# Moving first-pass score chunks of one half of the heads into the MLP steps of a transformer kernel

**Profiler page.** How to read it: one execution, slowest core, us unless ns; L and a number is a source line. 1 busy time by engine, 2 the same in 40 slices (tenths; PEclk the granted TensorE clock), 3 DMA queues, 4 the chain that set the end, 5 groups by cost and what they waited for, 6 DMA issues and landing times.

```text
span 1627.2 us, 30836 instructions
## 1 busy us (share of the span) xinstructions
PE 1245.8 (77%) x10950; PEld 894.7 (55%) x10950; DVE 1273.5 (78%) x2498; ACT 959.8 (59%) x1739; POOL 438.8 (27%) x638
## 2 busy tenths in 40 slices
PE   3588787788777787687787787878868878877774
PEld 2246565555555565555555556556646556565454
DVE  6789769869769868868968958967976986986875
ACT  5366566566557557556656646656646656664641
POOL 6311421421322312312412412222132142132324
PEclk8689899899899799989989979979979998988886
DMA  3333303304303203212121230230430330320000
GB/s 71 94 68 91 67 2 69 68 1 91 69 1 69 60 9 80 47 33 49 27 63 42 51 68 12 59 68 1 90 69 1 70 68 1 91 63 1 2 30 26
DMA packets 62339, 78.93 MB, mean 49 GB/s; under 512 B 10248, under 2 KB 49176, under 8 KB 57308
## 3 DMA queue, kind: packets, MB, share of 16 engines
q1 hardware_dynamic: 62176, 76.79, 21.2%
HBM read 11.36 MB, written 2.10 MB: 8 GB/s over the span
## 4 chain that ended last, share of the span: by engine, by line
PE 45%; DVE 30%; ACT 9%; issue 9%; DMA 5%; SPq 1%; POOL 0%; DVEq 0%; ACTq 0%; POOLq 0%
DVE plo L1512 9%; PE sums L766 6%; PE s L873 6%; DVE mx L1493 6%; PE s L730 5%; PE s L749 5%; PE work L883 5%; DMA km<-xn 4%; ACT probs L1025 3%; PE sums L760 3%; DVE stats L1357 2%; PE work L817 2%; PE work L845 2%; DVE hid L1466 2%; PE work L640 2%
## 5 line engine op out<-in xcount | busy, mean ns | idle before, releaser
L1025 ACT ACTIVATE probs<-s 128x512 f32<-128x512 f32 (+1 forms) x768 | 436.2, 575 | 385.2 <-PE s L749 368.3
L1512 DVE TENSOR_TENSOR plo<-probs 128x512 bf16<-128x512 f32 (+1 forms) x768 | 543.7, 725 | 115.3 <-ACT probs L1025 96.9
L1493 DVE TENSOR_REDUCE mx<-s 128x1 f32<-128x512 f32 (+3 forms) x600 | 346.5, 593 | 137.4 <-PE s L730 132.2
L749 PE MATMUL s<-qs,ks 128*128 128x128 f16 (+4 forms) x1584 | 304.9, 279 | 67.9 <-ACT probs L1025 35.0
L730 PE MATMUL s<-km,xq 68*128 68x128 f16 (+5 forms) x1584 | 230.2, 253 | 94.6 <-DVE mx L1493 71.3
L766 PE MATMUL sums<-probs,vbw 128*128 128x128 bf16 (+4 forms) x2208 | 263.5, 233 | 11.4 <-ACT probs L1025 7.1
L766 PE MATMUL sums<-plo,vbw 128*128 128x128 bf16 (+4 forms) x2208 | 254.7, 230 | 0.0
L730 PEld LDWEIGHTS s<-km,xq 68*128 68x128 f16 x1584 | 122.6, 117 | 200.8 <-DVE mx L1493 117.9
L749 PEld LDWEIGHTS s<-qs,ks 128*128 128x128 f16 x1584 | 129.2, 101 | 125.6 <-ACT probs L1025 61.5
L766 PEld LDWEIGHTS sums<-probs,vbw 128*128 128x128 bf16 x2208 | 159.1, 100 | 59.4 <-issue 21.6
L1194 POOL TENSOR_SCALAR rstd<-mv 128x4 f32<-128x4 f32 (+1 forms) x58 | 15.6, 269 | 572.0 <-DVE mv L1360 571.7
(11 more groups left out here) (146 smaller groups left out, 1872.6 us busy)
## 6 DMA issues: line engine op xcount, KB each, us to landing
ks<-hid SPq DMA_DIRECT2D x96, 256.0 KB, 4.2
xq<-hid SPq DMA_DIRECT2D x48, 256.0 KB, 3.9
ks<-k4lo SPq DMA_DIRECT2D x48, 256.0 KB, 3.8
qs<-q_hl SPq DMA_DIRECT2D x144, 64.0 KB, 2.9
km<-xn SPq DMA_DIRECT2D x24, 128.0 KB, 4.9
w_sb<-in_w SPq DMA_DIRECT2D x12, 256.0 KB, 3.7
rows_sb<-in_rows SPq DMA_DIRECT2D x6, 256.0 KB, 3.7
h<-in_x SPq DMA_DIRECT2D x2, 512.0 KB, 4.4
```

What stands on the lines that cost most here:

```text
L749: mm = pe.matmul(dst if f == 0 else packed(dst, f, 5), ks[:, u, f, :, :].rearrange("p i j -> p (i j)"), rhs, start=True, stop=True)
L1025: act.activation(probs[:, ph.buffer(n), 0:used], s2[:, c % 2, 0:used], ACT.Exp, scale=SCALE).then_inc(S.p_ready, 1)
L1493: ins = dve.tensor_reduce(mx[:, s, g:g + k], s1[:, c % 2, at:at + k * n].rearrange("p (k n) -> p k n", n=n), AX_X, ALU.max)
L1512: dve.tensor_tensor(plo[:, ph.buffer(n), 0:used], w, high, ALU.subtract).then_inc(S.lo_ready, 1)
```

**Old kernel.**

- median of 3 runs: 1632.13 us (1628.17 to 1632.24)
- the profiled execution: 1628.99 us, span 1627.2 us
- TensorE busy: 1245.8 us (77%)
- VectorE busy: 1273.5 us (78%)
- ScalarE busy: 959.8 us (59%)
- GpSimd busy: 438.8 us (27%)
- chain that ended last: PE 45%, DVE 30%, ACT 9%, issue 9%, DMA 5%

**Computes.**

```python
def layer(h, p):
    q, k, v = ...                                  # (h @ w + b), 16 heads of 8
    scores = jnp.einsum('bhqd,bhkd->bhqk', q, k) * scale
    scores = scores * smask                        # smask[i, j] = (i & j) == 0
    a = jax.nn.softmax(scores, axis=-1)
    att = jnp.einsum('bhqk,bhkd->bhqd', a, v)
    att = att.transpose(0, 2, 1, 3).reshape(Bx, Sx, Dx) @ wo + bo_
    h = _ln(h + att, g1, be1)
    ff = jax.nn.gelu(h @ w1 + b1_, approximate=False) @ w2 + b2_
    h = _ln(h + ff, g2, be2)
    return (h, None)
x = x + 0.5 * ffn(layernorm(x))
x = x + _ln(six layers of (layernorm(x) + pos))
x = x + 0.5 * ffn(layernorm(x))
```

**Change tried.** The steps of the first-pass chunks come from two written tuples instead of a formula. For half 0 the tuple has the same steps as the formula gave. For half 1 the formula gave steps 6 to 28, one chunk each; now chunks 0 to 4 stay at 6 to 10, each of the eight MLP steps (11 to 18) has two chunks, and the last two are at 19 and 20. The negation, the turn and the row copies, placed by the last chunk, move from steps 29 to 32 to steps 21 to 24.

```diff
-START_1, STEPS_1 = (0, 6), 23
-START_0, STEPS_0 = (2, 2), 28
+FIRST_1 = (6, 7, 8, 9, 10, 11, 11, 12, 12, 13, 13, 14, 14, 15, 15, 16, 16, 17, 17, 18, 18, 19, 20)
+FIRST_0 = (42, 43, 44, 45, 46, 48, 49, 50, 51, 52, 54, 55, 56, 57, 59, 60, 61, 62, 63, 65, 66, 67, 68)
@@ def maxima(cur, nxt):
     if cur:
         for c in range(MAX_CHUNKS):
-            places[1, c] = at(START_1) + STEPS_1 * c // MAX_CHUNKS
+            places[1, c] = FIRST_1[c]
     if nxt:
         for c in range(MAX_CHUNKS):
-            places[0, c] = at(START_0) + STEPS_0 * c // MAX_CHUNKS
+            places[0, c] = FIRST_0[c]
```

More of the change, by code:

```diff
@@ L1278, in affine @@
                     pool.tensor_tensor(hb, hb, rows_sb[:, 3:4, :].to_broadcast([P, TB, D]), ALU.add).then_inc(S.h_ready, 1)
+                    pool.wait_ge(S.h_ready, 1)
                 if cur is not None:
```

**Estimate beforehand.** TensorE was taken to set the pace in the MLP, and VectorE to limit the projections' gain. The terms 1.8 - 0.4 + 1.2 - 1.7 = +0.9 us per phase, about +10 over eleven, gave 1642 us, range 1619 to 1658.

**Outcome.** Slower: a run takes 2.8% more time than it did.

| | before | after |
|---|---|---|
| median of four runs | 1630.97 us | 1676.04 us (1673.78 to 1678.13) |
| ratio | | 1.0278 (95% interval 1.0256 to 1.0301) |
| span of the profiled execution | 1627.2 us | 1672.7 us |

The kernel became slower by 45 us, where 10 were forecast. It differs from the one before in one line more than the tuples: in the last phase with attention, GpSimd waits for its own addition of the norm's bias (`pool.wait_ge(S.h_ready, 1)`). That line runs once; GpSimd's next copy then starts 2.73 us after the addition's start instead of 2.62, so it is no cause of the 45 us.

A forecast was written before the change was run, and what follows sets the result against it.

The forecast's parts named there:

- Eight more chunks cost 8 x 0.22 = 1.8 us in the MLP, and 0.4 come back in the second MLP product: In the TensorE-bound MLP, eight added chunks cost 1.8 us per phase; about two chunks leaving its second product return 0.4.
- The turn between the second product and the norm costs 1.2 us: Behind the MLP, ScalarE's 1.00 us copy precedes the short exp, the second row copy the turned norm: 1.2 us lost per phase.
- The projections get 1.7 of ScalarE's 3.3 us back: Projections no longer share ScalarE with copies and waits of 3.3 us; VectorE, busy 12.61 of 14 us, limits the gain to 1.7.
- Eleven phases lose, and nothing else: The change acts in the eleven phases holding both attention and a tail, about +10 us over them.
- The sum: Per phase, 1.8 - 0.4 + 1.2 - 1.7 = +0.9 us, about +10 us over eleven phases.

**Why the prediction was wrong.**

The direction was right and the size was not: +10 us were forecast, with an upper bound of 1658 us, and the kernel took 1676.04 us.

- **The main cause.** The 45 us are two losses of about the same size. The first is the early turn of the maxima, which the chunks drew along: with only the last chunk, and so the turn, put back to its old steps, and the other chunks left in the MLP, the ratio to the kernel before fell from 1.0278 to 1.0132. The second is what stays then, about 20 us, in the main the chunks moved into a stretch where TensorE hardly waits (busy 13.21 of 13.77 us before). The MLP, to the start of its second product, grew from 13.90 to 15.98 us per full phase.
- **Eight more chunks cost 8 x 0.22 = 1.8 us in the MLP, and 0.4 come back in the second MLP product.** Right in kind, a little small: +2.1 and -0.3 us. Two chunks took 0.44 us between two MLP matmuls at best and 0.73 where VectorE, which reduced without a pause, held the second one back. The old places of most of these chunks were free: in the kernel before, TensorE had waits of 2.51 and 1.30 us for the norm in the steps they left, and with the turn put back late the norm without these chunks was only 0.25 us shorter than before.
- **The turn between the second product and the norm costs 1.2 us.** The step that failed. The mechanism was the named one: the short exp stood behind the 1.00 us copy, and the turned norm behind the second row copy. But the stretch from the last second-product group to the first projection grew from 11.76 to 14.46 us, 2.70 and not 1.2. With the turn put back late it was 11.51. The forecast named the copies and left out that the second row copy waits for its matmuls, which stood on TensorE behind the turn of the norm itself, so that from that turn to the copy of its result 2.41 us passed instead of 0.69; and that all this ran at 1.2 GHz (granted clock 0.50). With products added that nothing reads, the clock stayed at 2.4 GHz and the stretch was 13.24 us: 1.5 us of the growth stay at the full clock, 1.2 went with the lower one. Over ten phases what the forecast missed here, 2.70 less 1.2, makes 15 of the 35 us that it missed in all.
- **The projections get 1.7 of ScalarE's 3.3 us back.** Right: 19.79 to 18.00 us, 1.8.
- **Eleven phases lose, and nothing else.** Too few. The first attention phase has no MLP, and was put at nothing in the sum, without a reason. There the MLP steps are empty, so the sixteen chunks stand in one row and ScalarE waits 11.17 us for a score; the phase ended 8.4 us later. With the turn late and the row of chunks kept, it ended 2.0 us later: the turn, not the row, took most of it. The last of the eleven, which has no projections, lost next to nothing: everything behind the tenth took 0.6 us longer.
- **The sum.** 2.1 - 0.3 + 2.7 - 1.8 = 2.7 us per full phase where +0.9 was forecast; the timeline shows 3.65, with 0.9 more spread over the stretches between the projections and the next MLP, for which no run shows a cause. Ten times 3.65, and 8.4, and 0.6 at the end make the 45.5 us between the two spans.

The Trainium skill, page "Perfetto Trace Analysis", section "Tensor Engine Instruction (MATMUL, LD_WEIGHTS)", says that ScalarE, VectorE and GpSimd execute strictly first in, first out. The trace agrees: the norm's copy at 900.48 starts right behind the row copy of 899.78, 0.58 us long, though its data had come from a matmul that started ahead of the row copy's.

Left open: why the clock fell in the second norm in all ten phases after the change and in three of ten before. In one phase of each, TensorE was busy for 3.06 of the 5.76 us ahead of that turn after the change, and for 2.71 of 5.22 before, where the clock held, so its share of work just ahead doesn't tell the two apart; that filling holds the clock is all that the runs show. How much of the MLP's 2.1 us is VectorE's hold and how much TensorE's own work was not tried by itself; TensorE's busy time there grew by 2.4 us, from 13.21 to 15.64.

**What to carry to other kernels.**

Before work is moved, look at the two places, not at the work: here the chunks left waits in which they were free and went to a stretch where TensorE had next to none, so each cost its full length. Then follow what is placed by the last piece of that work: the turn came along unasked, and a copy of 0.58 us on an engine that executes in order held up the norm behind it by its own wait as well as by its length. And put phases that lack a stage into the sum by themselves.

**What the runs showed of the hardware.**

The granted clock and the time of a stretch are not one thing; what the lower clock cost depended on what stood in the chain. In the kernel before, the norm took 12.20 us in the three phases at about 0.6 and 11.57 in the seven at 1.00, a difference of 0.6. In the changed kernel, where matmuls of the turn stood in the norm's chain, it took 14.46 us at 0.50 and 13.24 with the clock held at 1.00, a difference of 1.2. And holding the clock was not free: with the turn late, the added products put the norm off by 0.6 us and gave back 0.4, and it took 11.79 us where it took 11.51 without them.
